# Five column blocks resized to 392, 512, 512, 448 and 320, a weight ring of 16, and a reordered first microsecond of loads and warm-up matmuls

## What was changed

The first loads of x and w all go through one queue, x ahead of w, and ScalarE and VectorE split x ahead of w for chunks 1 to 5. The first three chunks, not the first alone, run product by product over the four batch rows. There are ten warm-up matmuls of 512 columns in place of eight of 496. The block widths change, with the ring at 16 slots and the splitting of weights ahead of their use at most 5 pairs of chunks from the third block on. The attention steps on TensorE come one chunk later, and the transposes of hw and the first outputs later in block 1.

```diff
-WIDTH = [488, 496, 496, 352, 352]
+WIDTH = [392, 512, 512, 448, 320]
-RING = 18
+RING = 16
-PE_HIDDEN1, PE_HIDDEN2, PE_LOGITS, PE_TRANSPOSE, PE_SPREAD = 1, 2, 3, 6, 8
-ACT_GELU1, ACT_GELU2, ACT_EXP = 4, 5, 7
-DVE_MAX, DVE_NORM, DVE_DIAGONAL, DVE_COPIES = 6, 7, 8, 10
+PE_HIDDEN1, PE_HIDDEN2, PE_LOGITS, PE_TRANSPOSE, PE_SPREAD = 2, 3, 4, 7, 9
+ACT_GELU1, ACT_GELU2, ACT_EXP = 5, 6, 8
+DVE_MAX, DVE_NORM, DVE_DIAGONAL, DVE_COPIES = 7, 8, 9, 10
-AHEAD = [None, [3, 3, 4, 3, 3, 3, 4, 5], [5, 6, 6, 7, 7, 7, 7, 7], [7, 7, 7, 7, 7, 7, 7, 7]]
-SMALL_AFTER, KERN_AFTER = 3, 7
+AHEAD = [None, [3, 3, 4, 3, 3, 3, 4, 5], [5, 5, 5, 5, 5, 5, 5, 5], [5, 5, 5, 5, 5, 5, 5, 5]]
+PACK_AFTER, SMALL_AFTER, KERN_AFTER = 2, 4, 7
-WARM_SMALL, WARM_UP = 4, 8
-LOW_AT, HWT_AT, MIX0_AT = 5, 8, [9, 10, 11, 13]
+EARLY_CHUNKS = 3
+WARM_SMALL, WARM_UP = 4, 10
+LOW_AT, HWT_AT, MIX0_AT = 5, 9, [11, 12, 13, 13]
...
             for u in range(U0):
-                if 1 <= u < SINGLES:
+                if u < SINGLES:
+                    load_x(u)
                     sp.dma_start(w_land(u), rows_of(w_tiles[0], u)).then_inc(w_one_in[u], 16)
-                if u >= SINGLES:
+                else:
                     load_pair(chunks_of(u)[0] // 2)
-                load_x(u)
-                if u == 1:
+                    load_x(u)
+                if u == PACK_AFTER:
...
-            act.dma_start(w_land(0), rows_of(w_tiles[0], 0)).then_inc(w_one_in[0], 16)
-
...
+                if 1 <= u < SINGLES:
+                    hi_x(u)
                 hi_w(u)
-                if u >= 1:
+                if u >= SINGLES:
                     hi_x(u)
...
+                if 1 <= u < SINGLES:
+                    lo_x(u)
                 lo_w(u)
-                if u >= 1:
+                if u >= SINGLES:
                     lo_x(u)
...
-            def first_chunk():
+            def early_chunk(c):
+
                 w = WIDTH[0]
-                pe.wait_ge(x_first, 1)
+                if c == 0:
+                    pe.wait_ge(x_first, 1)
+                else:
+                    pe.wait_ge(x_hi_done, c)
                 for i, (x_part, w_part) in enumerate(((x_hi, w_hi), (x_lo, w_hi), (x_hi, w_lo))):
-                    pe.wait_ge((w_hi_done, x_split, w_split)[i], 1)
+                    pe.wait_ge((w_hi_done, x_split, w_split)[i], c + 1)
                     for b in range(BATCH):
-                        ins = mm(ps[:, 0, b, 0:w], x_part[:, 0, b * CH:(b + 1) * CH], w_part[:, 0, 0:w], start=i == 0, stop=False)
+                        ins = mm(ps[:, 0, b, 0:w], x_part[:, c, b * CH:(b + 1) * CH], w_part[:, c, 0:w],
+                                 start=c == 0 and i == 0, stop=False)
                 return ins
...
-                if q == 0:
-                    first_chunk().then_inc(chunk_used, 1)
-                    continue
...
+                if q < EARLY_CHUNKS:
+                    ins = early_chunk(q)
+                else:
...
```

More of the change, by code:

```diff
@@ L775, in _ @@
                 n, c = q // CHUNKS, q % CHUNKS
-                if q == 0:
-                    first_chunk().then_inc(chunk_used, 1)
-                    continue
[L779 to L785, removed]
+                if q < EARLY_CHUNKS:
+                    ins = early_chunk(q)
+                else:
+                    pe.wait_ge(w_split, unit(q) + 1)
+                    if n == 0:
+                        pe.wait_ge(x_split, unit(c) + 1)
+                    for b in range(BATCH):
+                        if c == 0:
+                            free_bank(n, b)
+                        ins = chunk(n, c, b)
                 ins.then_inc(chunk_used, 1)
```

## The program it belongs to

```python
# _L0_cond_ref: a per-batch mixed 128x128 kernel applied to x
h = gelu(cond @ W0 + b0); h = gelu(h @ W1 + b1)
att = softmax(h @ W2 + b2)                       # (32, 8)
agg_w = einsum('bk,koi->boi', att, weight); agg_b = att @ bias_k
y = einsum('boi,bih->boh', agg_w, x) + agg_b[:, :, None]
# _L0_ffn_ref(y)
base = einsum('bsd,od->bso', y, W_base) + b_base
weights = sparsemax(einsum('bsd,ed->bse', y, W_router) + b_router)
hh = einsum('bsd,edr->bser', y, lora_A)          # 8 experts, rank 16
out = x + base + einsum('bser,bse,ero->bso', hh, weights, lora_B)
```

## Baseline

| what | value |
|---|---|
| time, median of 3 (lowest to highest) | 230.46 us (230.21 to 231.53) |
| profiled execution: own time, span of its slowest core | 230.02 us, 228.2 us |
| spans of the 8 cores | 226.1 to 228.2 us |
| PE busy, share of the span | 222.9 us, 98% |
| DVE busy, share of the span | 150.9 us, 66% |
| ACT busy, share of the span | 69.6 us, 30% |
| share of the chain that ended last which is PE | 95% |

### One profiled run, no edit

The page is one execution under the profiler, slowest core; times in us unless marked ns, Lnnn a source line. Parts: engine busy times, 40 slices in busy tenths (PEclk is TensorE's granted clock), DMA queues, the critical chain, the costliest instruction groups (busy, mean ns, idle before and its releaser), DMA issues.

```text
span 228.2 us, 2766 instructions; the slowest of 8 cores (226.1 to 228.2 us)
## 1 busy us (share of the span) xinstructions
PE 222.9 (98%) x1107; PEld 196.9 (86%) x1107; DVE 150.9 (66%) x197; ACT 69.6 (30%) x106; POOL 18.9 (8%) x20
## 2 busy tenths in 40 slices
PE   7899999999999999999999999999999999999994
PEld 5788888888888888888888888899999999999992
DVE  1688999955998994999974433785563379731101
ACT  2568467977401024243121011141111140000000
POOL 0010004200000070000060000050000005000000
PEclk9999999999999999999999999999999999999999
DMA  6999999960079923248044226303434250300010
GB/s 138 268 313 314 316 329 302 319 247 7 0 178 293 361 81 120 82 127 265 36 152 152 63 58 199 126 0 109 144 118 116 76 190 0 126 34 0 32 34 34
DMA packets 17509, 33.43 MB, mean 146 GB/s; under 512 B 1488, under 2 KB 14424, under 8 KB 17240
## 3 DMA queue, kind: packets, MB, share of 16 engines
q1 hardware_dynamic: 15624, 30.24, 42.4%
q10 hardware_dynamic: 1872, 3.00, 3.8%
HBM read 29.05 MB, written 4.19 MB: 146 GB/s over the span
## 4 chain that ended last, share of the span: by engine, by line
PE 95%; DMA 2%; ACT 0%; DVE 0%; issue 0%
PE ps L698 31%; PE ps L699 31%; PE ps L700 31%; DMA res<-in_w_tiles 2%; PE ps L708 2%; ACT w_hi L339 0%; DVE res L612 0%; ACT u_hi L339 0%; PE ps L796 0%; PE ps L824 0%; PE ps L827 0%; PE ps L763 0%; PE ps L764 0%; PE ps L825 0%; PE ps L755 0%
## 5 line engine op out<-in xcount | busy, mean ns | idle before, releaser
L698 PE MATMUL ps<-w_hi,x_hi 128*128 128x496 f32 (+2 forms) x316 | 114.4, 362 | 0.0
L699 PE MATMUL ps<-w_lo,x_hi 128*128 128x496 f32 (+2 forms) x316 | 113.8, 360 | 0.0
L700 PE MATMUL ps<-w_hi,x_lo 128*128 128x496 f32 (+2 forms) x316 | 113.8, 360 | 0.0
L698 PEld LDWEIGHTS ps<-w_hi,x_hi 128*128 128x128 f32 x316 | 59.4, 188 | 6.7
L700 PEld LDWEIGHTS ps<-w_hi,x_lo 128*128 128x128 f32 x316 | 59.4, 188 | 6.7
L699 PEld LDWEIGHTS ps<-w_lo,x_hi 128*128 128x128 f32 x316 | 59.4, 188 | 6.5
L339 ACT ACTIVATE w_hi<-w_raw 128x992 fp32r<-128x992 f32 (+2 forms) x33 | 30.1, 927 | 86.7 <-DMA w_raw<-in_w_tiles 68.8
L464 DVE TENSOR_TENSOR acc<-acc,w_raw 128x992 f32<-128x992 f32 (+2 forms) x29 | 30.6, 1056 | 20.5 <-DMA w_raw<-in_w_tiles 20.5
L437 DVE TENSOR_TENSOR w_lo<-w_raw,w_hi 128x992 fp32r<-128x992 f32 (+2 forms) x33 | 34.8, 1054 | 0.0
L333 POOL PARTITION_ALL_REDUCE wsum_bc<-wsum x5 | 17.7, 3548 | 160.8 <-DVE wsum L470 160.8
L612 DVE TENSOR_TENSOR res<-ps,res 128x352 f32<-128x352 f32 (+1 forms) x20 | 11.4, 579 | 24.7 <-PE ps L700 24.1
(11 more groups left out here) (95 smaller groups left out, 113.4 us busy)
## 6 DMA issues: line engine op xcount, KB each, us to landing
w_raw<-in_w_tiles SPq DMA_DIRECT2D x14, 496.0 KB, 11.3
w_raw<-in_w_tiles SPq DMA_DIRECT2D x14, 352.0 KB, 3.4
x_raw<-in_x_t SPq DMA_DIRECT2D x5, 512.0 KB, 15.4
w_raw<-in_w_tiles SPq DMA_DIRECT2D x5, 488.0 KB, 13.5
res<-in_x_rows SPq DMA_DIRECT2D x3, 704.0 KB, 5.6
res<-in_x_rows SPq DMA_DIRECT2D x2, 992.0 KB, 9.0
out<-res ACTq DMA_DIRECT2D x8, 248.0 KB, 2.3
x_raw<-in_x_t SPq DMA_DIRECT2D x6, 256.0 KB, 7.7
```

Source lines behind the costliest of these rows:

```text
L698: mm(dst, a_hi, m_hi, start=start, stop=False)
L699: mm(dst, a_hi, m_lo, start=False, stop=False)
L700: return mm(dst, a_lo, m_hi, start=False, stop=stop)
```

## Measured

Change in run time: -0.44%.

Over 20 runs each, the changed kernel took 229.26 us (median; 228.45 to 231.70) against 230.53 us: a ratio of 0.9956, 95% interval 0.9935 to 0.9977, so about 1.0 to 1.3 us faster, with an interval from 0.5 to 1.5 us. On another chip it gave 0.9958 (0.9928 to 0.9988). In some executions some cores ran at a granted clock of 0.82 to 0.92 and took 10 us or more longer, so the ratios and the times of the experiments leave these executions out (230.53 us counts three of them, without them it is 230.46), and three experiments are compared by one or two times, or by the spans of the cores that kept a clock of 0.98 or more.

A forecast was written before the change was run, and what follows sets the result against it. TensorE was taken to bound the kernel, busy 222.9 of 228.2 us. 230.46 - 1.4 (start) - 0.2 (tail) + 0.3 (stalls) = 229.2 us, then 229.0 for smoother first chunks; range 227.6 to 231.0.

The forecast's parts named there:

- The widths alone are worth nothing: All blocks: resizing moves columns but removes none, at 0.45 ns a column, unless 320 columns no longer hide the next weight load.
- The full pace comes earlier, worth 1.0 to 1.7 us: Kernel start: ten warm-ups close TensorE's 0.99 us gap; full pace comes two or three microseconds earlier, worth 1.0 to 1.7 us.
- 0.3 us of stalls in block 0: End of block 0: VectorE splits the last x near 37 us, when TensorE wants the last pair; 0.3 us allowed.
- the tail: End of the kernel: the last block's 320 columns in place of 352 should give 0.2 us.
- block 1 keeps its order without new waits: Block 1: its later steps keep their order with slack.
- The path to the other side: Last block: if 320 columns still take 0.16 us, 216 matmuls lose 3.2 us, giving 232.2 us; slower overall got 0.15.

## Review

### Why the prediction was right in its number and wrong in its reasons

The forecast was 229.0 us for a measured 229.26 us (before: 230.53 us), from a gain of 1.4 us at the start, 0.2 us at the end, and 0.3 us of new waits. The main cause is another one: matmuls of 512 columns are cheaper by the column. That gives 2.0 us, and a first block too narrow for its loads gives 1.8 us of it back. On the median core, 227.1 us before and 226.35 us after, that leaves 0.25 us, with 0.3 us won ahead of the first real matmul and 0.2 us at the end.

- **"The widths alone are worth nothing" failed.** It took 0.45 ns a column from matmuls of 488 and 352 columns and carried it to 512. That rate holds from 392 to 504 columns (0.452 to 0.454 ns). At 512 it is 0.444 ns: 227.1 ns a matmul, 4.7 ns under the line, and there are 432 such matmuls. The stretch behind block 0 took 178.55 us where the old rate would make it 180.6. With blocks of 504 columns in place of 512 blocks 1 and 2 took 97.59 us in place of 96.66. With the new blocks alone and the old start the kernel took 228.77 us, a ratio of 0.9959, as much as the whole change with 0.9956 (each within 0.003).
- **"The full pace comes earlier, worth 1.0 to 1.7 us" failed as a term of the sum.** It was read on the slowest core, which ran about nine matmuls of its first chunk at half the later pace; one other core ran four that way, and six of eight started at the full pace. On that one core there were about 2 us to win; over all cores the first real matmul moved from 6.44 to 6.14 us, though its data were there over 1 us earlier, as the ten warm-ups stood in front of it; with the new blocks and the old start it came at 5.58 us. On top of the new blocks the new start adds nothing that the runs can show (0.9959 without it, 0.9956 and 0.9958 with it, each within 0.003). With the old blocks it was worth about 0.4 us, by 16 cores of four executions. On the slowest core, where 488 columns took 0.44 us in the first chunk and 0.22 us later, the profile's granted clock reads 1.00 throughout, so that only the pace shows the lower level. The Trainium skill, "TensorE: Matmul & The Clock Gate", section "What's actually happening", says that the gate knows half rate and full rate; the 0.44 and 0.22 us agree. It also warns that the same kernel can come out with different numbers of slow matmuls at its start, and the eight cores here did.
- **"0.3 us of stalls in block 0" was far too small, and the place was wrong.** From its first matmul to block 1 a median core took 38.62 us, where the old 45.22 us less 8.4 us for the moved columns is 36.8. The waits stood at 9 to 22 us, while loads and splits were still being caught up, and not at the last pair, where VectorE, done at 40.03 us and not near 37, was still 7 us ahead of TensorE. The prediction compared VectorE's sum of work with TensorE's over the whole block; what counts is which pair is split when TensorE asks for it. With block 0 back at 488 columns, and 512 kept, the waits vanished but for 0.33 us on one core; the kernel took 227.5 us in two runs, and its cores a median of 225.2 us, where the changed kernel's took 226.1 and, on the same chip, those of the new blocks alone took 225.8.
- **The slowest core was overlooked.** The time is set by one core of eight. In the changed kernel's profile a late load of x held one core for 2.38 us, the granted clock fell to 0.50 for about 3 us, and its span was 229.0 us where the median core's was 226.35. In 20 runs the median core took 226.1 us and the slowest 227.4 us.
- **Right:** the tail, 3.30 to 3.09 us for a forecast gain of 0.2, and that block 1 keeps its order without new waits. The path to the other side, a matmul of 320 columns held at 0.16 us by its weight load, did not come: 146.5 ns, 0.458 ns a column.

That the sum hit is luck: the terms left out, 2.0 us won by 512 columns and about 2 us lost in block 0, nearly cancel. What stays open is why 512 columns are cheap. Matmuls of 512 columns of LoRA B took 226.8 ns when they started at columns 256 and 768 of its rows, and 231.3 ns from columns 352 and 864, so the start matters; whether 504 columns from such a start would be cheap too, no run shows. Open is also whether ten warm-ups cost something against eight (228.52 us with eight, 228.81 us with ten, intervals overlapping).

### What to carry to other kernels

Before counting a resize as neutral, measure the pace at the very width that it brings; a line through other widths missed 2% here, 504 columns were slower than 512, and 512 columns from another start in the row were 2% slower again. A first block must be wide enough that its matmuls cover the load and split of a chunk, pair by pair, or what is won elsewhere is waited away at the start. On eight cores, read the start on all of them: the slowest core shows its own accident, and an average core shows what the change does.

### What the runs showed of the hardware

- In this stream of fp32r matmuls, each with its own weight load, 512 columns took 227.1 ns from start to start, 504 took 229.0 and 496 took 224.6. The Trainium skill, "TensorE: Matmul & The Clock Gate", section "Wait — 56ns, not 53.3ns?", gives a column at 2.4 GHz plus about 2.5 ns for back-to-back matmuls, which as an estimate makes 215.8 ns for 512; the measured pace is 11 ns above that, 15 ns for 496 and 16.5 ns for 504, so that the excess is not fixed here and drops at 512.
- Matmuls of 512 columns whose moving rows lie at a pitch of 2048 columns took 226.8 ns when they started at columns 256 and 768 and 231.3 ns when they started at columns 352 and 864.
- One wait of 2.38 us on a TensorE that had been busy was followed, after the work had resumed, by a granted clock of 0.50 for about 3 us. Waits of 0.7 us on the other cores were not, nor was one of 1.87 us in the kernel with 504 columns.
- With x of the first chunk alone at the head of one queue and w behind it, VectorE's cast of x began at 3.78 us in place of 5.49 us, and ScalarE's part of w at 4.39 in place of 5.68 us (medians of eight cores). With the old width of 488 columns and the new start, the four cores that kept their clock had 3.71 and 4.42 us, so the narrower chunk is not what does it. The Trainium skill, "DMA: Bandwidth & Descriptors", section "Queues, rings and completion order", says that a DMA engine takes turns between the rows of SP and ACT that hold work; the trace agrees in so far as x, which no longer shares with w, came 1.7 us earlier.
